# Down product of the second double tile by seven products of blocks over pairs of chunks

**Trace summary.** How to read it: one execution, slowest core, us unless ns; L and a number is a source line. 1 busy time by engine, 2 the same in 40 slices (tenths; PEclk the granted TensorE clock), 3 DMA queues, 4 the chain that set the end, 5 groups by cost and what they waited for, 6 DMA issues and landing times.

```text
span 450.6 us, 7453 instructions
## 1 busy us (share of the span) xinstructions
PE 439.1 (97%) x2637; PEld 369.8 (82%) x2637; DVE 273.2 (61%) x519; ACT 184.9 (41%) x357; POOL 117.7 (26%) x172
## 2 busy tenths in 40 slices
PE   7999999899999999999998999999999999999996
PEld 7999999788888888787886888888888878888785
DVE  5952765667776664767832867685665553264465
ACT  2914222665556544444411444444444432233300
POOL 0132322533324400000030757532242001302210
PEclk9999999999999999999999999999999999999999
DMA  8989895536345425675685587451123249977862
GB/s 284 416 336 360 280 338 214 215 118 217 119 162 163 142 70 186 235 285 187 188 260 219 175 265 233 147 187 49 47 95 99 95 140 352 324 274 250 286 239 95
DMA packets 31687, 93.98 MB, mean 209 GB/s; under 512 B 4100, under 2 KB 5412, under 8 KB 30756
## 3 DMA queue, kind: packets, MB, share of 16 engines
q1 hardware_dynamic: 25924, 74.21, 46.4%
q0 software_dynamic: 5440, 18.94, 13.2%
q10 hardware_dynamic: 288, 0.37, 0.3%
HBM read 81.24 MB, written 12.27 MB: 208 GB/s over the span
## 4 chain that ended last, share of the span: by engine, by line
PE 88%; DVE 6%; DMA 2%; issue 2%; POOLq 1%; POOL 0%; ACT 0%; DVEq 0%
PE bk L1230 16%; PE bk L1231 16%; PE bk L1232 16%; PE bk L1426 9%; PE bk L1323 8%; PE bk L1325 8%; PE bk L1324 8%; PE bk L1160 3%; PE bk L1394 3%; DMA mb<-aw_dram 1%; DMA par<-params 1%; DVE small L726 1%; DVE phase L716 1%; PE bk L1173 1%; PE bk L1175 1%
## 5 line engine op out<-in xcount | busy, mean ns | idle before, releaser
L1230 PE MATMUL bk<-y_hi,w_hi 128*128 128x512 f32 x308 | 120.8, 392 | 2.0 <-DVE y_lo L551 1.8
L1231 PE MATMUL bk<-y_lo,w_hi 128*128 128x512 f32 x308 | 119.9, 389 | 0.0
L1232 PE MATMUL bk<-y_hi,w_lo 128*128 128x512 f32 x308 | 119.9, 389 | 0.0
L1230 PEld LDWEIGHTS bk<-y_hi,w_hi 128*128 128x128 f32 x308 | 57.8, 188 | 15.9 <-issue 4.1
L1323 PE MATMUL bk<-hs_hi,ds 128*128 128x512 f32 x176 | 69.5, 395 | 0.4 <-DVE hs_lo L575 0.4
L1325 PE MATMUL bk<-hs_hi,ds 128*128 128x512 f32 x176 | 68.6, 390 | 0.0
L1324 PE MATMUL bk<-hs_lo,ds 128*128 128x512 f32 x176 | 68.6, 390 | 0.0
L1232 PEld LDWEIGHTS bk<-y_hi,w_lo 128*128 128x128 f32 x308 | 57.8, 188 | 12.0
L1231 PEld LDWEIGHTS bk<-y_lo,w_hi 128*128 128x128 f32 x308 | 57.8, 188 | 11.7
L546 DVE TENSOR_TENSOR w_lo<-stage,w_hi 128x512 fp32r<-128x512 f32 (+1 forms) x44 | 28.9, 657 | 51.9 <-ACT w_hi L931 51.9
L1105 POOL DMA_DIRECT2D mb<-aw_dram x40 | 21.6, 540 | 88.9 <-issue 55.7
(11 more groups left out here) (114 smaller groups left out, 570.3 us busy)
## 6 DMA issues: line engine op xcount, KB each, us to landing
ds<-ds_dram SPq DMA_DIRECT2D x44, 512.0 KB, 4.5
stage<-wgu SPq DMA_DIRECT2D x22, 512.0 KB, 3.6
mb<-aw_dram POOLq DMA_DIRECT2D x40, 272.0 KB, 3.7
toep<-k_dram SPq DMA_DIRECT2D x16, 512.0 KB, 5.4
mby<-aw_dram POOLq DMA_DIRECT2D x24, 272.0 KB, 4.8
we_sb<-we SPq DMA_DIRECT2D x6, 1024.0 KB, 8.0
ds_dram<-wd_pair SPq DMA_DIRECT2D x11, 512.0 KB, 3.3
uy<-ut SPq DMA_DIRECT2D x4, 1024.0 KB, 9.2
```

The lines of the kernel that those rows point to most:

```text
L1230: pe.matmul(bank[:, :], w_hi[:, f % 2, w, rows], y_hi[:, y, c, :], start=(start and c == 0), stop=False, skip_group_check=True)
L1231: pe.matmul(bank[:, :], w_hi[:, f % 2, w, rows], y_lo[:, y, c, :], start=False, stop=False, skip_group_check=True)
L1232: last = pe.matmul(bank[:, :], w_lo[:, f % 2, w, rows], y_hi[:, y, c, :], start=False, stop=(c == 1), skip_group_check=True)
```

**Starting point.**

| what | value |
| --- | --- |
| time, median of 3 runs | 452.94 us (452.62 to 456.21) |
| the profiled execution's own time | 452.31 us |
| its span in the profile | 450.6 us |
| TensorE matmuls busy | 439.1 us (97%) |
| VectorE busy | 273.2 us (61%) |
| ScalarE busy | 184.9 us (41%) |
| GpSimd busy | 117.7 us (26%) |
| HBM read, written | 81.24 MB, 12.27 MB |

**Reference program.**

```python
def _L0_ffn_ref(x, W_gate, W_up, W_down):          # D_MODEL 512, D_FF 1376
    xf = x.reshape(-1, x.shape[-1])
    up = jnp.einsum('td,fd->tf', xf, W_up)
    gate = jax.nn.silu(jnp.einsum('td,fd->tf', xf, W_gate))
    h = gate * up
    y = jnp.einsum('tf,df->td', h, W_down)
    return y.reshape(out_shape)

def _L1_cond_ref(x, weight, adapter_ids):
    w = weight[adapter_ids]
    return jnp.einsum('bsi,boi->bso', x, w)

def _L1_ffn_ref(x, route_w, A, Bw):                # E 8 experts of rank R 16
    logits = jnp.einsum('bsd,ed->bse', x, route_w)
    topk_v, topk_idx = jax.lax.top_k(logits, 1)
    route_weight = jax.nn.one_hot(topk_idx[..., 0], E, dtype=logits.dtype) * topk_v
    h = jnp.einsum('bsd,erd->bser', x, A)
    wh = route_weight[..., None] * h
    return jnp.einsum('bser,eor->bso', wh, Bw)

x = x + _L0_ffn_ref(_L0_cond_ref(x, ...), W_gate, W_up, W_down)
x = x + _L1_ffn_ref(_L1_cond_ref(x, weight, ids), route_w, A, Bw)
```

**Modification.** In the second double tile the down product is computed over pairs of chunks of h. The token axis (even and odd tile), the hidden axis (first and second chunk of a pair) and the output axis (first and second 256 columns) are each cut in two, and seven products of blocks stand for eight: four with differences of h (T1 to T4, by VectorE) and four with sums of the weights (S1 to S4). Chunk 10 has no partner and takes four products. The list `DOWN` holds the 25 steps: bank pair, block of h, block of weights, group of pairs. GpSimd computes the sums of the weights in the first gate and up stage, ScalarE and VectorE split them, and they go to `ws_dram`; the down stage loads blocks of 256 KB of weights from `ds_dram` or `ws_dram` into eight slots. The banks are added to the residual in parts, while sums go on in them. The residual is kept in h's order of tokens (row, then sequence), so the routing products read `x1` with a stride and `pe_turn` writes with one. Part of the last tile's routing products moves ahead of the last down products. Left out below are mostly waits, the addresses of the blocks of h, and the calls of the new functions in the gate and up stages (in the first: `dve_split_ws` and `act_split_ws` each two chunks; in the second, at its end: high and low parts of the first two groups and T1 and T3 of them).

```diff
+DOWN = ([("sum", "B11", "A11", g) for g in range(3)] + [("rest", "B21", "A12", g) for g in range(2)]
+        + [("sum", "T2", "S2", g) for g in range(3)] + [("rest", "B21", "A12", 2)] + [("sum", "T3", "S3", g) for g in range(3)]
+        + [("rest", "L11", "A11", None), ("sum", "L11", "A21", None)] + [("sum", "T4", "A22", g) for g in range(3)]
+        + [("odd", "T1", "S1", g) for g in range(3)] + [("odd", "L12", "A21", None), ("odd", "L12", "S3", None)]
+        + [("odd", "B22", "S4", g) for g in range(3)])
+DOWN_PAIRS = {0: (1, 2), 1: (0, 3), 2: (4,), None: (5,)}
+DOWN_H = list(dict.fromkeys((h, g) for _, h, _, g in DOWN))
+DOWN_T = [("T1", 0), ("T3", 0), ("T1", 1), ("T3", 1), ("T1", 2), ("T3", 2), ("T2", 0), ("T2", 1), ("T4", 0),
+          ("T2", 2), ("T4", 1), ("T4", 2)]
+DOWN_X = [(2, 0, 0), (7, 1, 0), (11, 1, 2), (12, 0, 0), (16, 0, 2), (20, 1, 2)]
+DOWN_UNIT = [sum(len(DOWN_PAIRS[g]) for _, _, _, g in DOWN[:i]) for i in range(len(DOWN) + 1)]
+SLOTS = 8
...
+        ws_raw = sb("ws_raw", [P, 4, 2, 2 * P], F32, r_mb)
+        ws = sb("ws", [P, 4, 2, 2 * P], F32R, r_mb)
+        dh_hi = [sb(f"dh_hi{i}", [P, 2, TILE], F32R, o) for i, o in enumerate((r_sum, r_whi + 7168, r_whi))]
+        dh_lo = [sb(f"dh_lo{i}", [P, 2, TILE], F32R, o) for i, o in enumerate((r_sum + 4096, r_wlo + 7168, r_wlo))]
+        t2 = [sb("t2_0", [P, 2, TILE], F32, r_t + 8704), sb("t2_1", [P, 2, TILE], F32, r_y + 53248)]
+        dw = [sb(f"dw{i}", [P, 2, 2 * P], F32R, o) for i, o in enumerate((r_ds, r_ds + 2048, r_st, r_st + 2048, r_st + 4096, r_st + 6144,
+                                                                        r_whi + 11264, r_wlo + 11264))]
         x1 = [sb("x1_0", [P, C, TILE], F32, r_x), sb("x1_1", [P, C, TILE], F32, r_uy + 16384)]
+        out_half = sb("out_half", [P, 4, 2, HALF], F32, r_uy + 57344)
...
+        down_ps = {"sum": (bk[5], bk[1]), "rest": (bk[4], bk[2]), "odd": (bk[0], bk[3])}
...
+            def store_ws(p):
+                sp.wait_ge(ws_lo, p + 1)
+                sums_ = slice(0, 4) if p < 5 else slice(2, 3)
+                sp.dma_start(ws_dram[p].rearrange("p (s k) -> p s k", s=4)[:, sums_, :],
+                             ws[:, sums_, :, :].rearrange("p s i d -> p s (i d)").bitcast(F32)).then_inc(ws_out, 16)
+            def load_dw(step):
+                _, _, block, g = DOWN[step]
+                for i, p in enumerate(DOWN_PAIRS[g]):
+                    u = DOWN_UNIT[step] + i
+                    if u >= SLOTS:
+                        was = max(n for n in range(len(DOWN)) if DOWN_UNIT[n] <= u - SLOTS)
+                        sp.wait_ge(down_done, 2 * was + 2)
+                    elif u < 2:
+                        left_step(sp, 2 * F - 1)
+                    elif u < 6:
+                        sp.wait_ge(wlo_done, part_count(1, F - 1 if u < 4 else F - 2, PART_D))
+                    else:
+                        sp.wait_ge(p3_done, 2 * F - 1)
+                    if block[0] == "A":
+                        half = slice(2 * P * (block[1] == "2"), 2 * P * (block[1] == "2") + 2 * P)
+                        weights = ds_dram[2 * p + (block[2] == "2")].rearrange("p (i d) -> p i d", i=2)[:, :, half]
+                    else:
+                        n = int(block[1]) - 1
+                        weights = ws_dram[p].rearrange("p (s i d) -> p s i d", s=4, i=2)[:, n, :, :]
+                    sp.dma_start(dw[u % SLOTS][:, :, :].bitcast(F32), weights).then_inc(dw_in[u % SLOTS], 16)
...
-            load_ds(2 * F)
-            load_ds(2 * F + 2)
-            load_ds(2 * F + 3)
-            load_ds(2 * F + 1)
+            sp.wait_ge(ws_out, 16 * 6)
+            for step in range(5):
+                load_dw(step)
             store(1)
             sp.wait_ge(out_done, 16 * 2 * C)
             load_x(3)
-            for m in range(2 * F + 4, NT * F):
-                load_ds(m)
+            for step in range(5, len(DOWN)):
+                load_dw(step)
...
-            x = x1[t % 2][:, c, :].rearrange("p (b h) -> p h b", h=H)
-            down = [down_even, down_odd][t % 2][c][:, :].rearrange("p (h b) -> p h b", b=BT)
-            dve.tensor_tensor(x, down, x, ALU.add).then_inc(x1_done, 1)
-
-        def dve_end_x1(dve):
-            for c, tok in END_X1:
-                dve.wait_ge(chunk_done, (NT - 1) * C + c + 1)
-                dve.wait_ge(x1_in[1], 16 * 2)
-                dve.tensor_tensor(x1[1][:, c, tok], down_odd[c][:, tok], x1[1][:, c, tok], ALU.add).then_inc(end_x1, 1)
+            x = x1[t % 2][:, c, :]
+            dve.tensor_tensor(x, [down_even, down_odd][t % 2][c][:, :], x, ALU.add).then_inc(x1_done, 1)
+        def dve_end_x1(dve, c, seq):
+            dve.wait_ge(down_done, 2 * len(DOWN) - 3 * (1 - c))
+            dve.wait_ge(down_added, 4)
+            x, down = (v.rearrange("p (h b) -> p h b", b=BT)[:, :, seq] for v in (x1[1][:, c, :], down_ps["odd"][c][:, :]))
+            dve.tensor_tensor(x, down, x, ALU.add).then_inc(end_x1, 1)
+        def dve_down_x1(dve, n):
+            step, t, first_ = DOWN_X[n]
+            if n == 3:
+                dve.wait_ge(down_added, 2)
+            if n == 5:
+                dve.wait_ge(down_added, 6)
+            for c in range(2):
+                dve.wait_ge(down_done, 2 * step + c + 1)
+                dve.wait_ge(x1_in[t], 16 * 2)
+                x = x1[t][:, first_ + c, :]
+                dve.tensor_tensor(x, down_ps[DOWN[step][0]][c][:, :], x, ALU.add).then_inc(down_added, 1)
+        def dve_down_t(dve, block, g):
+            if block == "T1":
+                dve.wait_ge(dhlo_done, lo_count("B11", g))
+                h_made(dve, 1, 0, g)
+                left, right = "B12", "B11"
+            if block == "T3":
+                dve.wait_ge(dt_done, t_count("T1", g))
+                h_made(dve, 1, 1, g)
+                left, right = "B22", "B12"
+            if block == "T2":
+                dve.wait_ge(dt_done, t_count("T1", g))
+                h_made(dve, 1, 1, g)
+                if g == 0:
+                    dve.wait_ge(h_o_done, 2 * F)
+                if g == 1:
+                    dve.wait_ge(p3_done, 2 * F)
+                if g == 2:
+                    dve.wait_ge(dhlo_done, lo_count("T2", 0))
+                    dve.wait_ge(dt_done, t_count("T4", 0))
+                left, right = "B22", "T1"
+            if block == "T4":
+                dve.wait_ge(dt_done, t_count("T2", g))
+                dve.wait_ge(dhlo_done, lo_count("B21", g))
+                left, right = "B21", "T2"
+            dve.tensor_tensor(down_h(block, g), down_h(left, g), down_h(right, g), ALU.subtract).then_inc(dt_done, 1)
+        def dve_down_lo(dve, j):
+            block, g = DOWN_H[j]
+            n = len(DOWN_PAIRS[g])
+            dve.wait_ge(dhhi_done, j + 1)
+            dve.tensor_tensor(dh_lo[j % 3][:, 0:n, :], down_h(block, g), dh_hi[j % 3][:, 0:n, :].bitcast(F32), ALU.subtract).then_inc(dhlo_done, 1)
+        def dve_split_ws(dve, p):
+            sums_ = slice(0, 4) if p < 5 else slice(2, 3)
+            dve.wait_ge(ws_hi, p + 1)
+            dve.tensor_tensor(ws[:, sums_, 1, :], ws_raw[:, sums_, 1, :], ws[:, sums_, 0, :].bitcast(F32), ALU.subtract).then_inc(ws_lo, 1)
+        def dve_down_pairs(dve):
+            dve_down_lo(dve, 2)
+            dve_down_t(dve, "T1", 2)
+            dve_down_t(dve, "T3", 2)
+            dve_down_lo(dve, 3)
+            dve_down_t(dve, "T2", 0)
+            dve_down_t(dve, "T2", 1)
+            dve_down_lo(dve, 4)
+            dve_down_lo(dve, 5)
+            dve_down_x1(dve, 0)
+            dve_down_t(dve, "T4", 0)
+            dve_down_lo(dve, 6)
+            dve_down_t(dve, "T2", 2)
+            dve_down_lo(dve, 7)
+            dve_down_t(dve, "T4", 1)
+            dve_down_lo(dve, 8)
+            dve_down_t(dve, "T4", 2)
+            dve_down_lo(dve, 9)
+            dve_down_x1(dve, 1)
+            for j in (10, 11, 12):
+                dve_down_lo(dve, j)
+            dve_down_x1(dve, 2)
+            dve_down_lo(dve, 13)
+            dve_down_lo(dve, 14)
+            dve_down_x1(dve, 3)
+            for j in (15, 16, 17):
+                dve_down_lo(dve, j)
+            dve_down_x1(dve, 4)
+            for j in (18, 19, 20):
+                dve_down_lo(dve, j)
+            dve_route(dve, 2, 0)
+            dve_down_x1(dve, 5)
+            dve_down_lo(dve, 21)
+            dve_route(dve, 2, 1)
+            dve_down_lo(dve, 22)
+            dve_end_x1(dve, *END_X1[0])
+            dve_wht(dve, 2)
+            for c in range(C):
+                dve_out(dve, 2, c)
+            for c, seq in END_X1[1:]:
+                dve_end_x1(dve, c, seq)
...
+        def act_split_ws(act, p):
+            sums_ = slice(0, 4) if p < 5 else slice(2, 3)
+            act.wait_ge(ws_sums, p + 1)
+            if p:
+                act.wait_ge(ws_out, 16 * p)
+            act.activation(ws[:, sums_, 0, :], ws_raw[:, sums_, 1, :], ACT.Copy).then_inc(ws_hi, 1)
+        def act_down_hi(act, j):
```

(225 more changed lines are left out.)

68 lines of the change are left out of this document (32 added, 36 removed).

**After the run.** The kernel now needs 2.5% more time.

The changed kernel took 465.19 us (464.76 to 466.83, 4 runs) against 453.78 us of the kernel before in the same comparison: a ratio of 1.025, with a 95% interval of 1.0212 to 1.0288. It is slower by 11.4 us. The time lies outside the range of the prediction, and on the other side of the kernel before. The profiled execution took 464.76 us, with a span of 463.1 us.

A forecast was written before the change was run, and what follows sets the result against it. The prediction took TensorE, at full granted clock, to bound the kernel where the change acts. It summed 6.9 - 1.3 - 3 = 2.6 us gained, likeliest 450.3 us, with a range of 446.5 to 455.5.

The forecast's parts named there:

- The products saved, 6.9 us: Second double tile's down product: 264 products fall to 234, so thirty at 0.23 us, 6.9 us, leave the path.
- The end, a net loss of 1.3 us: Around the last down product: routing products moved ahead add 1.9 us, the shorter stretch behind saves 0.6 us.
- New TensorE waits of 3 us: Down stage of the second double tile: VectorE's crowding was taken to cost 3 us of new TensorE waits.
- VectorE, crowded in the first steps: Down stage: low parts, differences and residual sums take 49 us of VectorE, most crowded in the first six steps.
- The strongest way to the other side: Down stage: each of 39 loads or low parts 0.2 us late; 8 us of waits, kernel at 455.5 us.
- The weight sums of the first gate and up stage: First gate and up stage: the weight sums lie on engines that have room and cost nothing.

**Why the prediction was wrong.**

The prediction said 450.3 us, 2.6 us below the kernel before, as 6.9 us of products saved, less 1.3 us at the end, less 3 us of new TensorE waits. The kernel took 465.19 us.

The main cause is the place of one store in SyncE's list. The first nine blocks of down weights stand ahead of the store of tile 1, but only eight slots exist, so the ninth load waits for the down product's first step; the store, the residual load that waits for its end, and every further block wait behind it. TensorE then stood still for 6.5 us near 390 us and worked at half clock for some 4.6 us after it. With the store and the residual load moved ahead of the ninth block, and nothing else changed, the kernel took 457.58 us, and the trace had no wait for a block: it was 3.2 us slower than the kernel before in the same comparison, instead of 11.4 us. The second cause is VectorE's work on the differences. With about half of that work left out as well (T1 and T3 made over 8 of 512 columns), the kernel took 452.45 us.

Step by step:

- **The products saved, 6.9 us.** Right, as an amount of work. The down stage went from 264 products to 234, each 0.23 us apart. With the store early, VectorE's list in order of need, and T1, T3 and T4 cut to 8 columns, the distance from the first to the last of the stage's product triples was 63.2 us against 67.4 us before, where 62.6 us follow from thirty products fewer and 2.0 us of routing products more.
- **The end, a net loss of 1.3 us.** Near, at 1.5 us. From the last down product to the last weighing (VectorE's product of the routing weights, which starts at 455.62 us and takes 0.42 us) it took 4.9 us, where 5.0 were forecast. The whole stretch from the last triple of down products to the end became 0.5 us shorter, and 2.0 us of routing products moved ahead of it.
- **New TensorE waits of 3 us.** This is the step that failed. From 364 us to the last down product TensorE waited 6.9 us for blocks, 3.1 us for the last odd up sum and 1.3 us for low parts: 11.3 us. The forecast had priced only VectorE's share in the down stage, which is the 1.3 us; it had not followed SyncE's list, nor VectorE's list ahead of the stage.
- **VectorE, crowded in the first steps.** That VectorE would be short of room in the first six steps was right. Its low parts, differences and residual sums took 43.3 us (23.0, 12.5 and 7.8) and not 49: an instruction over 1024 columns takes 1.22 us and not twice 0.69, and the differences are 20 of 512 columns and not 22. Yet from 368 to 391 us it was busy for 21.0 of 23 us. What the forecast missed is where this hits first: ahead of the down stage, where two differences stand in front of the up sum that the last gate and up products wait for. The first down product came 3.7 us later behind a mark common to both traces, the next to last odd gate sum on VectorE (9.4 against 5.7 us), and this made the store still later, since the ninth load waits for the first down step. It was not a matter of two misplaced instructions: with just these two differences moved back, that wait fell from 3.1 to 0.6 us, a wait of 3.7 us for a low part took its place, and the kernel still took 461.89 us. With the store early and T1 and T3 cut to 8 columns it took 452.45 us, 5.1 us below the store early alone. That is the price of T1 and T3 in VectorE's original order, once the store is early.
- **The clock.** It was in no term. In the window from 396 to 400 us the granted clock is 0.50, the lower of its two levels (1.2 GHz against 2.4 GHz), and ten products took 4.6 us where ten at full clock take 2.3 us. The six at the start of the down stage cost 1.2 us more. So the low clock behind the waits cost 3.5 us beyond their own length. The 1.2 us of it may not come each time: with the store early the same wait of 3.1 us was followed by full clock. The Trainium skill, "TensorE: Matmul & The Clock Gate", Part 1, under "Wait — 56ns, not 53.3ns?", gives 426.7 ns from one product of 512 columns to the next at the low clock and 215.7 ns at the high one. The trace agrees at the low clock (0.43 us). At the high one these fp32r products start 0.227 us apart (30.15 us for 133 of them from 369.76 us on in the kernel before), and that is what was used here.
- **The strongest way to the other side** named block loads as the danger, for the wrong reason: it blamed their size and short rows. The early store left both as they were and took away the whole wait. The Trainium skill, "DMA: Bandwidth & Descriptors", "Rules for kernel authors", asks for 1 MiB or more per DMA for full bandwidth. In the changed kernel the 21 blocks of 256 KB with sums of weights took 7.6 us to land in the median, the other 18 took 4.6 us, and the 512 KB loads of the first double tile 5.3 us, so per byte the small ones were slower here too, in line with this. But in no run with the store early did TensorE wait for them for more than 0.2 us.
- **The weight sums of the first gate and up stage.** They cost nothing that the traces show: from 80 to 240 us TensorE was busy for 158.32 us with and without them.

Together: from the mark to the end the changed kernel takes 12.0 us more, 3.7 us of it ahead of the first down product, 8.8 us in the down stage and -0.5 us behind it. The 8.8 us are -6.8 us of products, +2.0 us of routing, 8.7 us of standing idle, 3.5 us of low clock, and 1.4 us left over. The first product behind a wait takes 0.47 to 0.50 us instead of 0.23, which may be a part of this; it was not tested.

With the store early and VectorE's list in order of need (low parts ahead of differences, no difference ahead of the last up sum) the kernel took 454.49 us, a ratio of 0.9988 (0.9955 to 1.0021). So with every order that was tried the change is worth nothing here as long as VectorE makes the differences. With T1, T3 and T4 left out but for 8 columns, the ratio was 0.9952 (0.991 to 0.9994), and the stage was 3.5 us shorter in its trace: VectorE's work gives back most of what TensorE saves. Whether a better order or another engine could keep more of it is open.

**What to carry to other kernels.**

When loads are cut into more and smaller pieces, count them against the slots up to the next thing in the same queue that is not a load: one piece too many ahead of a store turns a free store into a wait for the consumer, and everything behind it is late. When a faster algorithm takes products from the engine that bounds a stage, add up the work that it puts on the others in the stage's first microseconds, and on the last sums of the stage before, not over the stage as a whole. A wait of TensorE of several microseconds may cost more than its length, since the products behind it can run at the lower clock (here ten products in 4.6 us instead of 2.3, behind a wait of 6.5 us).

**What the runs showed of the hardware.**

The same wait of 3.1 us for the up sum was followed by a low clock in the changed kernel (0.67 granted from 372 to 376 us) and by full clock in the kernel with the early store (1.00 from 368 to 388 us). TensorE had the same instructions to this point in both, and in the second the DMA engines were busy during the wait (a share of 0.90 from 370 to 372 us, against 0.00 in the changed kernel). So not every such wait costs the clock, and here its price differed by over 1 us; why, no run shows.

Reading the 32 columns of a routing product's weights with a stride of 64 bytes cost TensorE next to nothing: a group of 64 took 1.99 us with contiguous columns and 2.02 us with the stride. The weight load itself took longer, 141 ns in the mean instead of 110, but it runs beside the products.
